# Key norms from a quadratic form, and chunks transposed on TensorE instead of by DMA

**Profile.** The page is one execution under the profiler, slowest core; times in us unless marked ns, Lnnn a source line. Parts: engine busy times, 40 slices in busy tenths (PEclk is TensorE's granted clock), DMA queues, the critical chain, the costliest instruction groups (busy, mean ns, idle before and its releaser), DMA issues.

```text
span 2579.9 us, 32854 instructions; the slowest of 8 cores (2551.4 to 2579.9 us)
## 1 busy us (share of the span) xinstructions
PE 2496.3 (97%) x11524; PEld 1125.6 (44%) x11524; DVE 1208.7 (47%) x1494; ACT 564.4 (22%) x857; POOL 195.4 (8%) x374
## 2 busy tenths in 40 slices
PE   2799999999999999999999999999999999999998
PEld 1344534444444444444444444444444444444444
DVE  2553275568433334433334668863333353333354
ACT  2465023333111111111111035521111111111100
POOL 0000000000000000000000000000000000000000
PEclk9899988899999999999999999999999999999999
DMA  7963247786656556566557965565565555555585
GB/s 168 204 116 86 39 62 112 121 146 98 92 87 90 86 87 90 84 88 90 84 88 121 185 107 87 82 99 87 85 90 88 84 90 86 86 90 86 86 149 105
DMA packets 106092, 258.69 MB, mean 100 GB/s; under 512 B 41808, under 2 KB 42064, under 8 KB 105680
## 3 DMA queue, kind: packets, MB, share of 16 engines
q0 software_dynamic: 53136, 193.49, 50.8%
q1 hardware_dynamic: 52800, 63.11, 11.0%
HBM read 422.76 MB, written 18.87 MB: 171 GB/s over the span
## 4 chain that ended last, share of the span: by engine, by line
PE 92%; DVE 3%; DMA 2%; issue 1%; ACT 1%; SPq 1%; DVEq 0%; ACTq 0%
PE ps L732 66%; PE ps L605 14%; PE ps L508 3%; PE ps L544 2%; PE ps L714 2%; PE ps L521 2%; DMA blk<-blk 2%; PE ps L563 1%; DVE blk L1101 1%; DMA blk<-x_tm 0%; PE ps L497 0%; SPq L422 0%; ACT blk L825 0%; SPq L412 0%; DVE blk L1004 0%
## 5 line engine op out<-in xcount | busy, mean ns | idle before, releaser
L732 PE MATMUL ps<-blk,ring 128*128 128x512 f16 x8064 | 1742.6, 379 | 7.6 <-DVE tu L1246 3.2
L732 PEld LDWEIGHTS ps<-blk,ring 128*128 128x128 f16 x8064 | 788.4, 98 | 961.2 <-issue 11.8
L605 PE MATMUL ps<-blk,ring 128*128 128x512 f16 x1792 | 412.2, 393 | 2.9 <-DVE tu L1151 2.8
L605 PEld LDWEIGHTS ps<-blk,ring 128*128 128x128 f16 x1792 | 179.9, 101 | 231.7 <-issue 74.9
L378 POOL DMA_DIRECT2D ring<-h_t x256 | 135.2, 528 | 1402.5 <-PE ps L732 1246.9
L1305 DVE TENSOR_TENSOR tb<-ps,ta 128x512 f32<-128x512 f32 x72 | 49.8, 692 | 399.8 <-PE ps L732 399.8
L1315 DVE TENSOR_TENSOR ring<-ring 128x2048 f16<-128x2048 f16 x72 | 88.2, 1225 | 178.1 <-PE ps L732 178.1
L945 ACT ACTIVATE blk<-ps,cst 128x512 f16<-128x512 f32 x64 | 44.1, 690 | 549.7 <-PE ps L732 549.7
L1256 DVE TENSOR_TENSOR tb<-ps,tb 128x512 f32<-128x512 f32 x72 | 49.8, 692 | 188.8 <-PE ps L732 188.6
L508 PE MATMUL ps<-blk 128*128 128x512 f16 x448 | 102.9, 393 | 33.0 <-DMA blk<-blk 31.0
L945 ACT ACTIVATE blk<-ta,cst 128x512 f16<-128x512 f32 x64 | 46.3, 724 | 335.7 <-DVE ta L1253 335.7
(11 more groups left out here) (96 smaller groups left out, 1301.4 us busy)
## 6 DMA issues: line engine op xcount, KB each, us to landing
ring<-h_t POOLq DMA_DIRECT2D x256, 512.0 KB, 5.9
ring<-w_t POOLq DMA_DIRECT2D x96, 512.0 KB, 9.6
blk<-x_tm SPq DMA_DIRECT2D x32, 512.0 KB, 6.1
blk<-x_fm SPq DMA_DIRECT2D x16, 512.0 KB, 9.4
part_fm<-blk SPq DMA_DIRECT2D x16, 512.0 KB, 6.4
blk<-part_fm SPq DMA_DIRECT2D x32, 256.0 KB, 19.9
out_fm<-blk SPq DMA_DIRECT2D x32, 256.0 KB, 9.6
ring<-wqkv_t POOLq DMA_DIRECT2D x8, 512.0 KB, 11.0
```

Source lines behind the costliest of these rows:

```text
L605: m = pe.matmul(out, left, right, start=(k in (1, 2, 5) and c == 0), stop=(c == 3), skip_group_check=k not in (1, 2, 5))
L732: m = pe.matmul(bank(k, G), w[:, kc * 128:(kc + 1) * 128], chunk(OPERAND[layer][k], kc), start=(first and kc == 0), stop=(kc == 15), skip_ ...
```

**Timings so far.**

| what | value |
|---|---|
| time, median of 3 runs | 2583.35 us |
| the profiled execution's own time | 2581.48 us |
| its span, slowest core (core 7) | 2579.9 us |
| spans of the 8 cores | 2551.4 to 2579.9 us |
| PE busy | 2496.3 us (97%) |
| DVE busy | 1208.7 us (47%) |
| ACT busy | 564.4 us (22%) |
| mean granted TensorE clock, core 7 | 0.981 |

**Computes.**

```python
xn = layernorm(x)
q, k, v = split(xn @ Wqkv + bqkv, 3)          # 1024 wide each
q = q / norm(q);  k = k / norm(k)             # per token
kv = sum over the 4096 tokens of (k * v)      # one row of 1024 per batch
attn = (q * kv) @ Wout + bout
h = silu(xn @ w1.T * w1_s) * (xn @ w2.T * w2_s)     # 4096 wide, ternary weights
h = gelu(h @ h1.T * h1_s);  h = gelu(h @ h2.T * h2_s)
out = x + attn + h @ w3.T * w3_s
```

**Change tried.** The norm of k = xn Wk + b is written as a quadratic form: with M = Wk [Wk^T, b] (1024 x 1025), the squared norm of a token is the sum over columns of (xn M') times [xn, 1], plus the square of b, where M' is the upper block triangle of M with the blocks off the diagonal, and the bias column, doubled. M' is formed once from a transposed copy of Wk, which the host lays out with the bias as a further column. For each chunk TensorE transposes the 128 x 1024 chunk, ACT copies the transposed chunk out of PSUM, TensorE forms the chunk's product with M' (blocks of the triangle only), and DVE multiplies by the token-major chunk and sums along the row. All roots are taken at the end. The own chunks come first, and both runs of queries follow the last chunk. Wk itself is loaded later; four x buffers instead of five; the slots of Wv are filled in the reverse order.

```diff
 # PSUM banks
+    for i in range(DC):
+        use(("G", 0, i), *range(3 * (i % 2), 3 * (i % 2) + 3))
     for g in range(NCH):
-        use(("kc", 0, g), *pair(g % 4))
...
+        use(("T", 0, g), 6 + g % 2)
+        use(("U", 0, g), *range(3 * (g % 2), 3 * (g % 2) + 3))
+    for s in range(2):
+        for oc in range(DC):
+            use(("q", s, oc), *pair((1, 2, 0)[oc % 3]))
...
 # GpSimd and SyncE: loads
             for u in range(4):
-                po.dma_start(out=at(33024 + u * 2048, 2048), in_=wqkv[4 + u, :, :]).then_inc(s_wk[u], 16)
+                po.dma_start(out=kt[u], in_=wkt[u, :, :]).then_inc(s_kt[u], 16)
...
+                if (kind, i, n) == ("w1", 0, 0):
+                    po.wait_ge(s_xt, NCH)
+                    for u in range(4):
+                        po.dma_start(out=at(33024 + u * 2048, 2048), in_=wqkv[4 + u, :, :]).then_inc(s_wk, 16)
...
-            for g in range(NCH):
-
-                sp.wait_ge(s_xt, g + 1)
-                if g >= 16:
-                    sp.wait_ge(s_mm["k"], g - 15)
-                sp.dma_start_transpose(out=own_tile(g), in_=xt[g][:, 0:D]).then_inc(s_tr[g % 16], 16)
...
+            for g in range(NXS, NCH):
+                sp.wait_ge(s_xt, g - NXS + 1)
+                load_tokens(g)
...
 # TensorE
+            def weights_gram(i):
+
+                room(("G", 0, i))
+                out, width = area(("G", 0, i)), row_width(i)
+                for e in range(DC):
+                    if i == 0 and e % 2 == 0:
+                        pe.wait_ge(s_kt[e // 2], 16)
+                    w = kt[e // 2][:, e % 2 * 1026:e % 2 * 1026 + 1025]
+                    for lo in range(0, width, 512):
+                        hi = min(lo + 512, width)
+                        m = pe.matmul(out[:, lo:hi], w[:, i * 128:(i + 1) * 128], w[:, i * 128 + lo:i * 128 + hi],
+                                      start=(e == 0), stop=(e == DC - 1))
+                m.then_inc(s_G, 1)
+
+            def transpose_chunk(g):
+                pe.wait_ge(s_xt, g + 1)
+                room(("T", 0, g))
+                out = area(("T", 0, g)).bitcast(F16)
+                for c in range(DC):
+                    m = pe.transpose(out[:, c * 128:(c + 1) * 128], xt[g][:, c * 128:(c + 1) * 128], eye)
+                m.then_inc(s_tp, 1)
+
+            def key_form(g):
+
+                pe.wait_ge(s_ev, g + 1)
+                if g < 2:
+                    pe.wait_ge(s_U, DC)
+                room(("U", 0, g))
+                out = area(("U", 0, g))
+                for i in range(DC):
+                    if g < 16:
+                        left = rows(xn_buf[g // 8], i)[:, g % 8 * 128:(g % 8 + 1) * 128]
+                    else:
+                        left = xT[g % NXT][:, i * 128:(i + 1) * 128]
+                    for b in range(3):
+                        lo, hi = max(i * 128, b * 512), min((b + 1) * 512, D + 1)
+                        if lo < hi:
+                            m = pe.matmul(out[:, lo:hi], left, mrow[i][:, lo - i * 128:hi - i * 128],
+                                          start=(i == 0), stop=(i == (3 if b == 0 else DC - 1)),
+                                          skip_group_check=True)
                 m.then_inc(s_mm["k"], 1)
...
-            first_keys()
-            for g in range(4, 16):
-                keys(g)
+            for i in range(DC):
+                weights_gram(i)
             pe.wait_ge(s_one, 16)
+            for g in range(LEAD):
+                transpose_chunk(g)
+            for g in range(NCH):
+                if g + LEAD < NCH:
+                    transpose_chunk(g + LEAD)
+                key_form(g)
             for s in range(2):
-                for g in range(16 + 8 * s, 24 + 8 * s):
-                    keys(g)
-                    if g == 24:
-                        norm_pair(0, 3)
                 for oc in range(DC):
                     query(s, oc)
...
 # ScalarE
+            def take_form(i):
+
+                ac.wait_ge(s_G, i + 1)
+                if i:
+                    ac.wait_ge(s_U, i)
+                src = area(("G", 0, i))
+                ac.activation(mrow[i][:, 0:128], src[:, 0:128], AF.Identity).then_inc(s_diag_u, 1)
+                ac.activation(mrow[i][:, 128:row_width(i)], src[:, 128:row_width(i)], AF.Identity,
+                              scale=f32(2.0)).then_inc(s_U, 1)
+
+            def take_chunk(g):
+
+                ac.wait_ge(s_tp, g + 1)
+                src = area(("T", 0, g)).bitcast(F16).rearrange("p (c t) -> p c t", c=DC)
+                if g < 16:
+                    dst = own_tile(g)
+                else:
+                    dst = xT[g % NXT].rearrange("p (c t) -> p c t", c=DC)
+                    if g >= 16 + NXT:
+                        ac.wait_ge(s_mm["k"], g - NXT + 1)
+                ac.activation(dst, src, AF.Identity).then_inc(s_ev, 1)
+
+            def key_roots():
+
+                ac.wait_ge(s_kq, NCH)
+                ac.wait_ge(s_bb, 1)
+                ac.activation(root, nsq, AF.Ln, bias=bias_sq).then_inc(s_kln, 1)
+                ac.wait_ge(s_kln, 1)
+                ac.activation(root, root, AF.Exp, scale=f32(-0.25)).then_inc(s_root, 1)
...
+            for i in range(DC):
+                take_form(i)
             for m in range(NCH // 2):
                 ahead = m + LEAD
                 if ahead < NCH // 2:
                     inverse_deviation(ahead)
-                square_k(2 * m)
+                take_chunk(2 * m)
                 if ahead < NCH // 2:
                     normalise(2 * ahead)
+                take_chunk(2 * m + 1)
+                if ahead < NCH // 2:
                     normalise(2 * ahead + 1)
-                square_k(2 * m + 1)
-                key_root(m)
...
 # VectorE
-            def add_bias(g):
+            def square_sum(g):
 
                 ve.wait_ge(s_mm["k"], g + 1)
...
+                ve.scalar_tensor_tensor(unread, area(("U", 0, g))[:, 0:D + 1], 1.0, xt[g][:, 0:D + 1],
+                                        ALU.mult, ALU.mult, accum_out=nsq[:, g:g + 1]).then_inc(s_kq, 1)
...
             for m in range(NCH // 2):
                 ahead = m + LEAD
                 if ahead < NCH // 2:
                     measure(2 * ahead)
                     measure(2 * ahead + 1)
                     aggregate(2 * ahead)
                     aggregate(2 * ahead + 1)
-                add_bias(2 * m)
+                square_sum(2 * m)
                 if ahead < NCH // 2:
                     shift(ahead)
-                add_bias(2 * m + 1)
-                if m:
-                    scale_chunk(2 * m - 2)
-                    scale_chunk(2 * m - 1)
...
+                square_sum(2 * m + 1)
+            bias_square()
+            for j in range(8):
+                for g in range(4 * j, 4 * j + 4):
+                    scale_chunk(g)
+                norm_pair(*divmod(j, 4))
...
```

More of the change, by code:

```diff
@@ L20 @@
 f32 = np.float32
-TILES = [2, 3, 0, 1]
 NCH = 32
@@ L26 @@
 LEAD = 2
-NXS = 5
+NXS = 4
+NXT = 4
 MSCALE = 0.0625
@@ L70, in ring_order @@
         ring.add(("q", 0, u))
-    for u in range(4):
+    for u in (3, 2, 1, 0):
         ring.add(("v", 0, u))
@@ L104, in pair @@
         return 2 * n, 2 * n + 1
+    for i in range(DC):
+        use(("G", 0, i), *range(3 * (i % 2), 3 * (i % 2) + 3))
     for g in range(NCH):
-        use(("kc", 0, g), *pair(g % 4))
[L108 to L113, removed]
+        use(("T", 0, g), 6 + g % 2)
[3 more added lines that the diff above has]
+            use(("q", s, oc), *pair((1, 2, 0)[oc % 3]))
+            if (s, oc) in ((0, 3), (1, 3)):
+                use(("qn", s, 0), 6, 7)
     for i, banks in zip(ROWS, ((0, 1), (2, 3, 4), (6, 7), (0, 1), (2, 3), (5,), (4,), (6,))):
@@ L136, in build_program @@
     wqkv = nc.dram_tensor("wqkv_t", [12, 128, 2048], F32, kind="ExternalInput").ap()
+    wkt = nc.dram_tensor("wkt", [4, 128, 2052], F32, kind="ExternalInput").ap()
     wout = nc.dram_tensor("wout_t", [4, 128, 2048], F32, kind="ExternalInput").ap()
@@ L185, in build_program @@
         wk = [at(33024 + kc * 1024, 1024) for kc in range(DC)]
-        xs = [at(41216 + j * 2048, 2048).bitcast(F32) for j in range(NXS)]
+        xs = [at(33024 + j * 2048, 2048).bitcast(F32) for j in range(NXS)]
+        xT = [at(45856 + j * 1024, 1024) for j in range(NXT)]
+        kt = [at(57344 + u * 2052, 2052) for u in range(4)]
+        unread = at(49952, 1026).bitcast(BF16)[:, 0:1025]
         kp = [at(51456 + j * 1024, 1024).bitcast(BF16) for j in range(3)]
         kp_odd = tu[:, :].bitcast(BF16)
-        kb = [ta[:, :].bitcast(F16), tb[:, :].bitcast(F16)]
         rq_b = at(54528, 2048).bitcast(F32)
@@ L194, in build_program @@
         bn = [small[:, 192 + 12 * j:204 + 12 * j] for j in range(2)]
-        rsum = small[:, 216:217]
+        rsum, bias_sq = small[:, 216:217], small[:, 217:218]
         rsum_h = at(57088, 2)[:, 0:1]
@@ L246, in build_program @@
         s_x = [sem(f"s_x{j}") for j in range(NXS)]
```

(101 more changed lines are left out.)

**Effect.** New time over old: 1.0487, so slower.

The changed kernel takes 2708.05 us (median of 4 runs), the kernel before 2582.35 us beside it: a ratio of 1.0487, 95% interval 1.0464 to 1.0511, or 125.7 us more. 2738 us was forecast, with a range of 2660 to 2785.

What follows compares the result with a forecast made beforehand. A circle of waits was to bound the key loop: fourteen pairs of 20.5 us (287 us), two last some 13, then queries 56 to 58; gram rows start near 398 instead of 243 us, 155 later: 2738 us, range 2660 to 2785.

Steps and rivals of the forecast that it cites:

- All work behind the start of the gram rows: Everything behind the gram rows' start, 242.95 us before, is TensorE's and should move with that start, 155 us later.
- The waits for DMA transposes: Ahead of the gram rows, keys wait on DMA transposes, such as one of 19.06 us; the change removes these waits.
- The columns per chunk: TensorE's key work: columns per chunk nearly halved; transposes and form have 5,640 columns a chunk, 2.4 us.
- A pair was to run serially: Key loop: the circle of waits makes each pair of chunks run serially, 16 us at full clock.
- Transposes and form: TensorE's products per chunk: 5,640 columns, 2.4 us, some 2.8 with the one-column products (estimate).
- the copy: ACT's copy of a transposed chunk: 1.12 us, counted twice in a pair's serial length.
- the four statistics: DVE's four statistics in a pair's serial length, 0.68 us each; with one normalisation of 1.23, 4.0 us.
- TensorE's clock was to fall in the gaps: Products follow gaps of 4 to 6 us, at about half clock (0.58), so a pair takes 20.5 us, not 16.
- The term that was too large: Length of one pair in the key loop: 20.5 us with the lowered clock, so fourteen pairs make 287 us.
- the last two: The two last pairs of the key loop, behind the fourteen: some 13 us.
- The way to a faster time: If the circle doesn't bind, DVE's 6.3 us a pair sets the pace: 2537 us; chance 0.06 faster by over 2%.

**Why the prediction was right.**

The main cause, outright: the change made the key norms slower because its engines wait for each other in a circle. For each pair of chunks VectorE takes the statistics of a later pair only behind the square sum of an earlier chunk, and the shift that a normalisation needs only behind another; ScalarE copies a transposed chunk only behind those deviations and that normalisation; TensorE multiplies only what is copied; the square sum needs the product. So a pair of chunks takes 18.8 us, though from 43 to 293 us, 13.3 pairs, VectorE is busy 68.1 us and ScalarE 61.2: about 5 us a pair (length; busy PE, PEld, DVE, ACT, POOL; PEclk, DMA share, GB/s).

```profile
43.00:293.00 250.00, 123.26 (x759) 70.35 (x757) 68.07 (x143) 61.18 (x81) 4.24 (x8) 0.68 0.31 76
```

With VectorE's square sums put one step later in its list, and no instruction added or taken away, a pair takes 7.6 us, the gram rows start at 218.73 us instead of 371.24, and the kernel is 0.9919 (0.9879 to 0.9959) of the time before, where the change is 1.0487. The order alone cost 152.5 us, more than the 128.3 us that the change lost.

Point by point:

- All work behind the start of the gram rows was to move with it: right. From the first gram row to the end it is 2337.0 us before and 2335.7 after.
- The waits for DMA transposes were to go: right; from 43 to 293 us neither TensorE nor VectorE nor ScalarE waits for a DMA. The columns per chunk were to be nearly halved: that holds for the form alone (4,616 instead of the 8,192 of 16 products of 512); with the transposes it is 5,640. What both are worth shows once the circle is cut: the gram rows then start 24.2 us sooner than before.
- A pair was to run serially, 16 us at full clock: right in kind, a little long. With the gaps filled by useless products, so that the clock stays at 1.00, it is 15.2 us. Transposes and form took 2.78 us there (0.61 and 2.17), as forecast (2.8); the copy took 1.01 us, not 1.12, and the four statistics 2.38 us in the chain of the change (114.06 to 116.44 us), not 2.72.
- TensorE's clock was to fall in the gaps: right. After gaps of 3.86 and 5.74 us eight transposes take 1.01 us instead of 0.47 and the form 3.0 to 4.05 instead of 2.15, at a granted clock of 0.50 to 0.62. Filling the gaps gave back 45.2 us, so of the lost time about a third is the clock's. The Trainium skill, TensorE: Matmul & The Clock Gate, section "HAM oscillation — how this bites in real kernels", says that waits between bursts of products (there for DMA) bring the clock down, so that every burst starts at the lower level; the trace agrees, here with waits for ScalarE's copies and a clock of 0.50 in the second product of the pair.
- The term that was too large is the pair, put at 20.5 us and measured as 18.8. In the pair from 99.43 us TensorE's part was 9.37 us (1.01 + 3.30, 1.01 + 4.05) where 10.1 was allowed, and the rest 9.6 us where 10.4 was. Fourteen pairs took 257 us (44.66 to 301.65) instead of 287, the last two 9.6 instead of 13; they began 4.7 us later than forecast, and the gram rows start at 371 us, not 398. That is nearly all of the 30 us by which 2738 exceeds 2708.05.
- The way to a faster time that was named, 2537 us if the circle doesn't bind and VectorE's 6.3 us a pair set the pace, is opened by the later square sums, but gives about half of what was reckoned: 2537 us meant 46 us less than before, and the gram rows start 24.2 us sooner, the whole time is 27 us shorter (2531.36 us against 2558.73). That 2531 lies near 2537 is chance: 2537 was reckoned from 2583 us, a time with some 25 us more in it from a stretch in which TensorE's clock was 0.81 on some cores, and 2531 has no such stretch. The pair is 7.6 us and not 6.3, in part since x arrives late: from 43 to 155 us VectorE waits 18.3 us for x, and 20.3 us for deviations.

The circle could be read before any run, from the order of the lists alone. The Trainium skill, Perfetto Trace Analysis, section "Tensor Engine Instruction (MATMUL, LD_WEIGHTS)", says that VectorE and ScalarE run their queues strictly in order. The trace agrees: from 43 to 293 us VectorE stands 185.1 us before square sums, and the next statistics stand behind them, though none of them waits for x in that stretch. The waits of the kernel after (engine, line, waited for: us in total, times, longest; L1066 is the square sum, L526 the product, L508 the transposes, L871 the copy, L841 the deviations from the statistics of L1051, L848 the normalisation, L1056 the shift):

```profile
DVE blk L1066 <- PE ps L526: 185.1, 26, 14.0
...
PE ps L508 <- ACT blk L871: 126.7, 27, 5.8
...
ACT blk L841 <- DVE blk L1051: 101.8, 13, 8.3
ACT blk L848 <- DVE blk L1056: 80.8, 13, 6.8
```

Three engines each wait on the next, and none is busy for even half of the 250 us (TensorE 123.3, much of it at a low clock): that is how this circle looks in a table of waits.

Not tried was the other link by itself (statistics ahead of the square sums, the shift left behind them). How the 24.2 us that the kernel without the circle gains divide between the transposes and the fewer columns stays open as well.

**What to carry to other kernels.**

When work moves to engines that wait for each other, add up one turn through the lists in their written order, not each engine's busy time: here each engine's own work came to about 5 us a pair (at full clock, on TensorE) and the turn to 18.8. Put the consumer of a result at least one step behind the work that feeds the next step; moving one short instruction of VectorE per pair gave 75 us, moving its square sums by a step 152.5. And when TensorE stands in such a turn, price its products at the clock that follows a gap.

**What the runs showed of the hardware that wasn't expected.**

- Useless products made the kernel faster: 574 more of 512 columns in the gaps, and the gram rows start 45.2 us sooner, with the granted clock at 1.00 in place of 0.50 to 0.62.
- After a gap of 5.7 us it is nearly always the whole next product that is slow, and the one right behind it that is fast: 1.01 + 4.03 and 0.73 + 2.17 us, pair after pair, with VectorE's shift moved ahead of the square sum. In the change, where each product follows a gap, the form takes anything from 3.0 to 4.05 us.
- Cores of one execution that do the same work were granted different clocks: with the change cores 2 and 3 had 0.81 from about 474 to 634 us and the other six 1.00 from 500 us on, for spans of 2705 to 2707 us beside 2679 to 2684. In the kernel before, cores 6 and 7 had 0.81 from about 346 to 504 us, and cores 0 and 1 from about 117 to 278 us, so that their gram rows started at 264 to 267 us instead of 241 to 247. It was two neighbours each time, for about 160 us; what sets it off is not shown.
